# Moving two adds on GpSimd and two matmul groups on TensorE inside a software-pipelined turn

**Trace summary.** The page is one execution under the profiler, slowest core; times in us unless marked ns, Lnnn a source line. Parts: engine busy times, 40 slices in busy tenths (PEclk is TensorE's granted clock), DMA queues, the critical chain, the costliest instruction groups (busy, mean ns, idle before and its releaser), DMA issues.

```text
span 812.7 us, 17227 instructions
## 1 busy us (share of the span) xinstructions
PE 689.5 (85%) x4254; PEld 407.6 (50%) x4254; DVE 655.8 (81%) x2531; ACT 353.4 (43%) x787; POOL 284.0 (35%) x333
## 2 busy tenths in 40 slices
PE   2663994067899999999999999999999999999876
PEld 1553663045555555555555555555555555555432
DVE  5998885876888888888888888888888888888752
ACT  4001992012455444445545554444454444445543
POOL 1000000012444444444444444444444444444433
PEclk9999995589999999999999999999999999999988
DMA  7000000101333334433333333333333344342223
GB/s 249 15 0 1 0 0 14 33 27 51 79 81 97 97 93 100 95 110 87 85 85 85 85 85 85 85 85 85 85 93 95 92 100 96 97 104 60 60 61 71
DMA packets 45186, 61.06 MB, mean 75 GB/s; under 512 B 21560, under 2 KB 24108, under 8 KB 44652
## 3 DMA queue, kind: packets, MB, share of 16 engines
q1 hardware_dynamic: 43028, 60.13, 28.8%
q10 hardware_dynamic: 1944, 0.66, 0.4%
q0 software_dynamic: 192, 0.01, 0.0%
HBM read 55.77 MB, written 5.02 MB: 75 GB/s over the span
## 4 chain that ended last, share of the span: by engine, by line
PE 64%; DVE 19%; issue 9%; ACT 2%; DVEq 2%; POOL 2%; DMA 1%; ACTq 0%; SPq 0%; POOLq 0%
PE bank L1257 13%; PE bank L1166 13%; PE bank L1222 6%; PE bank L1178 5%; PE bank L1205 4%; PE bank L1275 4%; PE bank L1250 4%; PE bank L1251 3%; DVE h_all L887 3%; DVE same L663 3%; DVE st_h L893 2%; PE bank L1099 2%; PE bank L1110 2%; PE bank L1155 1%; DVE top L928 1%
## 5 line engine op out<-in xcount | busy, mean ns | idle before, releaser
L512 ACT ACTIVATE skill_rows<-bank,b1T,w_scale 128x512 f32<-128x512 f32 x256 | 194.5, 776 | 52.8 <-PE bank L1251 51.6
L1166 PE MATMUL bank<-feat_parts 128*128 128x256 f32 (+3 forms) x512 | 159.6, 446 | 8.7 <-DVE feat_parts L833 7.6
L407 POOL TENSOR_TENSOR feat_parts<-skill_rows 128x512 f32<-128x512 f32 x64 | 80.9, 1265 | 220.5 <-DVE skill_rows L966 220.5
L485 ACT ACTIVATE feat_parts<-bank 128x384 f32<-128x384 f32 (+2 forms) x96 | 36.7, 383 | 212.0 <-DVE feat_parts L839 209.4
L1257 PE MATMUL bank<-skill_rows,w_sb 128*64 128x512 f32 x256 | 125.4, 611 | 0.2
L1258 PE MATMUL bank<-skill_rows,w_sb 128*64 128x512 f32 x256 | 125.4, 611 | 0.0
L1166 PEld LDWEIGHTS bank<-feat_parts 128*128 128x128 f32 x512 | 90.8, 193 | 50.0 <-issue 20.2
L374 POOL TENSOR_TENSOR same<-h_all,mean_h 128x256 f32 (+1 forms) x32 | 19.5, 608 | 164.7 <-DVEq L1030 164.6
L833 DVE TENSOR_TENSOR_SCAN feat_parts<-same,feat_parts 128x512 f32<-128x512 f32 x64 | 74.6, 1207 | 0.0
L1222 PEld LDWEIGHTS bank<-eT,feat_parts 128*128 128x128 f32 x512 | 64.7, 192 | 4.3
L1222 PE MATMUL bank<-eT,feat_parts 128*128 128x64 f32 x512 | 65.7, 272 | 0.0
(11 more groups left out here) (249 smaller groups left out, 1332.6 us busy)
## 6 DMA issues: line engine op xcount, KB each, us to landing
same<-factor_d SPq DMA_DIRECT2D x32, 512.0 KB, 4.4
skill_rows<-w_d SPq DMA_DIRECT2D x32, 512.0 KB, 6.2
feat_parts<-w_d SPq DMA_DIRECT2D x32, 512.0 KB, 6.1
skill_rows<-skill_row_d SPq DMA_DIRECT2D x4, 1024.0 KB, 7.8
out<-o_sb SPq DMA_DIRECT2D x32, 128.0 KB, 6.3
w_sb<-in_L_ffn_W ACTq DMA_DIRECT2D x2, 256.0 KB
w_d<-wT SPq DMA_DIRECT2D x32, 16.0 KB, 1.4
table_k<-table_d SPq DMA_DIRECT2D x9, 2.5 KB
```

What stands on the lines that cost most here:

```text
L407: pool.tensor_tensor(half[:, n, :], tm[:, 2 * n, :], tm[:, 2 * n + 1, :], ALU.add).then_inc(po_half, 1)
L512: act.activation(hid[:, e, :], h_bank[e % 2][:, :], ACT.Gelu, bias=b1T[:, e:e + 1], scale=w1_scale[:, e:e + 1]).then_inc(ac_gelu, 1)
L1166: last = pe.matmul(n_bank[sc % 2][:, 0:WIDE[sc]], xs[:, k, sc * P:(sc + 1) * P], xs[:, k, sc * P:S], start=(k == 0), stop=(k == NK - 1))
```

**Timings so far.**

| what | value |
|---|---|
| time, median of 3 | 813.21 us |
| the profiled execution, its own time | 814.54 us |
| its span | 812.7 us |
| PE, DVE, ACT, POOL busy | 85%, 81%, 43%, 35% |
| chain that ended last: PE, DVE, issue | 64%, 19%, 9% |
| one turn, from the first L1257 of its start (399.65) to that of the next (418.86) | 19.21 us |
| GpSimd, one each: L386 and L392 (pow, 128x4), L393, L397, L407, L412 | 1.02, 0.62, 0.61, 1.26, 1.27 us |
| VectorE L850 in the norm of h (408.34, GpSimd idle) | 0.16 us |
| VectorE L893, four of them from 407.63 | 0.60 us |
| ScalarE L512, gelu of experts 2 and 3, from 407.89 | 1.44 us |
| ScalarE L523, the weights' copy, from 413.78 | 0.27 us |
| TensorE L1250 and L1251, one expert's first layer in the chain of waits | 0.22 and 0.21 us |

**Reference program.**

```python
h = tok(x, mask)                                   # running counts, 64 channels
# attention, per step t
x_t    = normalised(0.97 * x_state + relu(v_prev @ Dx.T))
a_star = einsum('bdn,bn->bd', rho, x_t)
y_t    = relu(_ln(a_star) @ Dy.T) * relu(x_t)
v_star = _ln(y_t @ E.T)
rho_t  = 0.97 * rho + _ln(v_prev)[:, :, None] * x_t[:, None, :]
h = h + v_star
# experts
xn = layernorm(layernorm(h)) * gamma + beta
w_full = softmax of the two largest of (xn @ Wr + br), zero elsewhere
for e in range(8):
    y = y + (gelu(xn @ W1[e] + b1[e]) @ W2[e] + b2[e]) * w_full[..., e, None]
h = h + y
```

**Patch.** On GpSimd, `add_pairs(i - 4, 1)` and `add_halves(i - 4)` no longer stand around `z_scale(i - 1)` at the head of the turn but behind `centred(i - 1)`. On TensorE, `hidden(k, 4)` stands ahead of `values(i)`, and `weights_T(t)` ahead of `y_core(i)`. On ScalarE two conditions become one, with the same instructions.

```diff
             def turn(i, att, res, rt, mlp, done, ahead, side):      # GpSimd
+                if res:
+                    z_scale(i - 1)
+                    centred(i - 1)
                 if done:
                     add_pairs(i - 4, 1)
-                if res:
-                    z_scale(i - 1)
-                if done:
                     add_halves(i - 4)
-                if res:
-                    centred(i - 1)
                 if ahead:
                     centred_input(i + 1)
...
                 if mlp:
                     gelu(k, 2)
-                if mlp:
                     gelu(k, 3)
...
                     hidden(k, 3, 1 - side)
+                    hidden(k, 4, 1 - side)
                 if att:
                     values(i)
                 if mlp:
-                    hidden(k, 4, 1 - side)
                     expert_out(k, 0)
                     expert_out(k, 1)
-                if att:
-                    y_core(i)
                 if rt:
                     weights_T(t)
+                if att:
+                    y_core(i)
                 if mlp:
                     hidden(k, 5, 1 - side)
                 if done:
```

More of the change, by code:

```diff
@@ L1298, in turn @@
                 if mlp:
-                    hidden(k, 4, 1 - side)
                     expert_out(k, 0)
                     expert_out(k, 1)
+                if rt:
+                    weights_T(t)
                 if att:
                     y_core(i)
-                if rt:
-                    weights_T(t)
                 if mlp:
```

**Effect.** Run time went down by 1.2%.

The changed kernel takes 803.12 us (median of 4, 802.86 to 804.21) against 813.28 us for the kernel before: a ratio of 0.9875, 95% interval 0.986 to 0.989. Its profiled execution took 803.1 us, with a span of 801.3 us against 812.7.

The account below looks back on a forecast made before the run. TensorE was taken to set the pace of a 19.21 us turn, with waits ahead of VectorE's last diagonal and the fold. A fold 0.44 us earlier per turn, over 28 full turns, saves 12 us: 801 us, range 796 to 809.

Parts of the forecast that it names:

- the first collision: Head of the turn: VectorE's L850 takes 0.82 us beside GpSimd's L407, 0.16 with GpSimd idle; mostly hidden behind TensorE's scores.
- the second: VectorE's L887 waits out GpSimd's L412, on the path; removal brings L887, last two diagonals and norm statistics 0.6 to 0.7 us earlier.
- No new collision in the adds' new place: Behind the norm, VectorE works on operands from PSUM, which did not stretch beside GpSimd.
- TensorE waits 0.4 us for a gelu: Fifth first layer, now ahead of the values, needs expert 2's gelu, estimated to end near 408.15; about 0.4 us waiting stays.
- The fold waits for GpSimd's sum: The fold waits for the sum, no longer the transposed weights, and starts near 413.75 instead of 414.19.
- 28 turns of 0.44 us: Full turns: each 0.44 us shorter from the fold's earlier start; over 28 full turns 12 us.

**Why the prediction was right, and where its steps missed.**

The main cause of the outcome is the second of the two adds on GpSimd. In the kernel before it ran beside VectorE's residual: the first of the four residual instructions was held until the add had ended, for 0.94 us instead of 0.27, and the other three followed. The four took 1.52 us against 0.87 without the add, ahead of the diagonals on which TensorE waited. With that one instruction moved behind the norm of h and nothing else changed, the kernel took 794.54 us against 814.79, and the mean turn went from 19.19 to 18.52 us.

- *VectorE waits out GpSimd's two adds; the first collision, with L850 in the statistics of z, is hidden, and the second, with the four L887 of the residual, is on the path.* Held. The forecast took 0.6 to 0.7 us for the residual; it is 0.65, and GpSimd's norm starts 8.97 us into the turn instead of 9.62 (407.21 less 398.24, and 409.27 less 399.65, the turn's start being its first expert output matmul). With the first add still at the head, L850 takes 0.82 us as before and the kernel is at its fastest, 794.54 us, so the first collision was hidden, as said. The Trainium skill, "SBUF — State Buffer", section "SBUF: two separate sides", describes a pair of ports that a GpSimd operation and a VectorE operation with two SBUF inputs share as an exclusive lock, held for the whole instruction. The traces agree for the adds: L850 ended at 403.76 and the add beside it at 403.73, L887's last three ran from 406.81, when the other add ended. They do not agree for GpSimd's pow on 128x4, which also reads SBUF: beside L386 (1.02 us from 404.55) VectorE's L922, with both inputs in SBUF, took 0.19 us from 404.67, so here the measurement decides, and only GpSimd instructions on larger tiles (L393 on 128x256, 0.62 us, and the adds on 128x512, 1.27 us) are seen to hold VectorE.
- *No new collision in the adds' new place, as VectorE reads PSUM there.* Held: two of L963, with one operand from PSUM, take 1.41 us beside the adds and took 1.41 before at the same place beside other GpSimd work. But the collision of VectorE's routing (0.60 us instead of 0.22 at the least) with GpSimd's L393 was not seen, and it stays.
- *TensorE waits 0.4 us for a gelu, ahead of the fifth expert's first layer in its new place.* Mis-sized: it measured 0.52, and the layer behind it took 0.39 and 0.21 us instead of 0.22 and 0.21. The gelu of expert 2 ended at about 8.75 us into the turn, forecast 8.50.
- *The fold waits for GpSimd's sum, 14.10 us into the turn.* Missed. The sum was ready at 13.93, but TensorE came only at 14.21, because of the wait before, and did not stop. What made up for it was not in the forecast: with no wait ahead, the fold took 0.88 us instead of 1.07. So the turn gained 0.33 us up to the fold and 0.19 in it, together 0.52, where 0.44 was forecast from the fold's start alone. The wait that was forecast does appear, 0.15 us, with the fifth layer back behind the values, and 0.25 us with GpSimd's move alone.
- *28 turns of 0.44 us, 12 us in all, and nothing else.* This step failed: the gain of a full turn was taken too small, and other turns did change. The full turns gave 14.5 us, but the first turns and the stretch ahead of them took 3.1 back. That the forecast of 801 us lies only 2.1 us from the 803.12 measured is in part luck: one error was too small a gain in the full turns, the other no loss in the first ones. In turn 2 there are no expert layers to cover VectorE's routing, the transpose in its new place waited 1.26 us for it, and in the profiled execution the granted clock fell to 0.51 behind that wait: 18.02 us instead of 14.18. With the old order in that turn alone the kernel took 798.82 us instead of 803.12. Only the steady turn had been read; turns 0 to 3 carry other sets of work.
- *The change as one thing.* The forecast did not part the gain. GpSimd's move of both adds alone took 797.32 us, TensorE's moves alone 809.57, against 813.96 for the kernel before. Beside GpSimd's move TensorE's are worth nothing in a full turn (18.67 us with them, 18.65 without), and they bring the 1.26 us wait in turn 2.

On the clock, the Trainium skill, "TensorE: Matmul & The Clock Gate", section "Part 1: The HAM clock gate (the "warmup" mystery)", says that activity releases the throttle and that the default is the lower clock. The changed kernel's fall behind a stretch with TensorE busy for half the time agrees. But with only the fifth layer put back behind the values, the same wait and the same busy time left the clock at 1.00 and turn 2 at 15.21 us, so what tips it here stays open. With the old order in turn 2 alone, turn 2 came back to 14.19 us, but the lower clock turned up in turn 1 instead, which took 17.02 us against 14.01. So of the 4.3 us between 803.12 and 798.82 only the 1.03 us of the wait, 15.21 less 14.18, are accounted for without the clock, and of the 2.9 us between the two profiled spans 1.99 came after the last copy of z, in work that both kernels share.

**What to carry to other kernels.**

An instruction on an engine that is a third busy can still be the one that costs: look for VectorE instructions that are longer than their like elsewhere in the same trace, and see whether they end with a GpSimd instruction. (The same look finds the routing's multiplication, 0.60 us instead of 0.22 beside GpSimd's L393, in every kernel here.) Move only the one that stretches work on the path, to where VectorE reads PSUM, and look at what then releases the next wait: two adds moved made GpSimd's sum the limit, one did not. A new order for the steady turn has to be read in the turns that fill the pipeline too, where the work that used to cover a wait is absent.

**What the runs showed of the hardware that had not been expected.**

The eight fold matmuls ended 0.88 us after the matmuls before them where they followed straight on, and 1.07 to 1.10 us after the end of a wait of 0.15 to 0.25 us: the short wait cost about 0.2 us more than its own length. A 128x4 pow of 1.02 us on GpSimd did not hold a two-input VectorE instruction from SBUF (0.19 us), where adds of 1.27 us did. And with the same 2.54 of 5 us of busy TensorE ahead, the granted clock fell to 0.51 in one kernel and stayed at 1.00 in another.
